# Attention in groups of four units with three pairs of score banks

## The edit

TensorE now runs the scores of four units and directly behind them the values of the same four. The score banks become three pairs (`ps_s`, six banks), and the accumulator and the bank of the small jobs become one each. The values of the first batch go through the six score banks and are read by VectorE (even chunks) and ScalarE (odd chunks) before the loop.

```diff
                                                    twice[:, 4 * k + j, :, :].rearrange("p a d -> p (a d)"), ident[:, :])
                     last.then_inc(x_tr, 1)
 
-    RING = 4
+    GROUP, SLOTS, RING = 4, 3, 4
     y_hi = m.sb("y_hi", [P, 2, BLK], F16)
     y_lo = m.sb("y_lo", [P, 2, BLK], F16)
     v = m.sb("v", [P, 2, CHUNKS, HEADS, D])
     sig = m.sb("sig", [P, RING, 2, BLK])
     accS = m.sb("accS", [P, 2, BLK])
-    ps_s = [m.ps(f"ps_s{i}", [P, 2, BLK]) for i in range(2)]
-    acc = [m.ps(f"acc{i}", [P, BLK]) for i in range(2)]
-    ps_p = [m.ps(f"ps_p{i}", [P, BLK]) for i in range(2)]
+    ps_s = [m.ps(f"ps_s{i}", [P, 2, BLK]) for i in range(SLOTS)]
+    acc = m.ps("acc", [P, BLK])
+    ps_p = m.ps("ps_p", [P, BLK])
     qk_mm, sig_ok, pv_mm, p_mm, p_read, o_read = map(m.sem, ("qk_mm", "sig_ok", "pv_mm", "p_mm", "p_read", "o_read"))
+    v0_mm, v0_read = m.sem("v0_mm"), [m.sem(f"v0_read_{engine}") for engine in ("dve", "act")]
+    FIRST = 2 * SLOTS
+
+    def first_bank(c):
+        return ps_s[c % FIRST // 2][:, c % 2, :]
     BLOCKS = BATCH * QB
     SPANS = BLOCKS * PAIRS
     UNITS = SPANS * CHUNKS
-    GROUPS = CHUNKS // 2
-    Y_AT, END_AT, V_AT = 1, 3, 5
-
-    y_done, v_done, jobs = {0: 1}, {c: c + 2 for c in range(CHUNKS)}, CHUNKS + 1
+    GROUPS = CHUNKS // GROUP
+    Y_AT, END_AT, V_AT = 1, 2, 3
+
+    y_done, v_done, jobs = {0: 1}, {}, 1
     for n in range(SPANS):
         if n + 1 < SPANS:
             jobs += 1
@@ -1618,9 +1623,9 @@
             job = 0
 
             def bank():
-                if job >= 2:
-                    pe.wait_ge(p_read, job - 1)
-                return ps_p[job % 2]
+                if job >= 1:
+                    pe.wait_ge(p_read, job)
+                return ps_p
 
             def project_y(n):
                 b, iq, hp = n // (QB * PAIRS), n // PAIRS % QB, n % PAIRS
@@ -1630,6 +1635,13 @@
                 nc.tensor.matmul(dst[:, :], lhsT, x_hi[:, cols], start=True, stop=False)
                 nc.tensor.matmul(dst[:, :], lhsT, x_lo[:, cols], start=False, stop=True).then_inc(p_mm, 1)
 
+            def first_v(c):
+                if c >= FIRST:
+                    pe.wait_ge(v0_read[c % 2], (c - FIRST) // 2 + 1)
+                rhs = w_v[:, :, :].rearrange("p a f -> p (a f)")
+                nc.tensor.matmul(first_bank(c), x_hi[:, c * P:(c + 1) * P], rhs, start=True, stop=False)
+                nc.tensor.matmul(first_bank(c), x_lo[:, c * P:(c + 1) * P], rhs, start=False, stop=True).then_inc(v0_mm, 1)
+
             def project_v(t):
                 dst = bank()
                 rhs = w_v[:, :, :].rearrange("p a f -> p (a f)")
@@ -1646,14 +1658,17 @@
             def scores(u):
                 n, j = divmod(u, CHUNKS)
                 t = n // (QB * PAIRS) * CHUNKS + j
-                if u >= 2:
-                    pe.wait_ge(sig_ok, u - 1)
+                if u == 0:
+                    for reader in v0_read:
+                        pe.wait_ge(reader, CHUNKS // 2)
+                if u >= SLOTS:
+                    pe.wait_ge(sig_ok, u - SLOTS + 1)
                 if j == 0:
                     pe.wait_ge(p_read, y_done[n])
                 for part, (xs, ys) in enumerate(((x_hi, y_hi), (x_hi, y_lo), (x_lo, y_hi))):
                     for h in range(2):
                         rows = slice(h * D, (h + 1) * D)
-                        last = nc.tensor.matmul(ps_s[u % 2][:, h, :], xs[rows, t * P:(t + 1) * P], ys[rows, n % 2, :],
+                        last = nc.tensor.matmul(ps_s[u % SLOTS][:, h, :], xs[rows, t * P:(t + 1) * P], ys[rows, n % 2, :],
                                                 start=part == 0, stop=part == 2)
                 last.then_inc(qk_mm, 1)
 
@@ -1661,25 +1676,24 @@
                 n, j = divmod(u, CHUNKS)
                 b, blk, hp = n // (QB * PAIRS), n // PAIRS, n % PAIRS
                 pe.wait_ge(sig_ok, u + 1)
-                if n % (QB * PAIRS) == 0:
+                if n % (QB * PAIRS) == 0 and b >= 1:
                     pe.wait_ge(p_read, v_done[b * CHUNKS + j])
-                if j == 0 and hp == 0 and blk >= 2:
-                    pe.wait_ge(o_read, blk - 1)
+                if j == 0 and hp == 0 and blk >= 1:
+                    pe.wait_ge(o_read, blk)
                 for h in range(2):
-                    last = nc.tensor.matmul(acc[blk % 2][h * D:(h + 1) * D, :], v[:, b % 2, j, 2 * hp + h, :], sig[:, u % RING, h, :],
+                    last = nc.tensor.matmul(acc[h * D:(h + 1) * D, :], v[:, b % 2, j, 2 * hp + h, :], sig[:, u % RING, h, :],
                                             start=j == 0 and hp == 0, stop=j == CHUNKS - 1 and hp == PAIRS - 1)
                 last.then_inc(pv_mm, 1)
 
             project_y(0)
             job += 1
             for c in range(CHUNKS):
-                project_v(c)
-                job += 1
+                first_v(c)
             for n in range(SPANS):
                 for g in range(GROUPS):
-                    u = n * CHUNKS + 2 * g
-                    scores(u)
-                    scores(u + 1)
+                    u = n * CHUNKS + GROUP * g
+                    for i in range(GROUP):
+                        scores(u + i)
                     if g == Y_AT and n + 1 < SPANS:
                         project_y(n + 1)
                         job += 1
@@ -1689,21 +1703,22 @@
                     if g == V_AT and n // (PAIRS * QB) + 1 < BATCH:
                         project_v(n + CHUNKS)
                         job += 1
-                    if u >= 2:
-                        mix(u - 2)
-                        mix(u - 1)
-            mix(UNITS - 2)
-            mix(UNITS - 1)
+                    for i in range(GROUP):
+                        mix(u + i)
             turn_out(BLOCKS - 1)
 
         @block.scalar
         def _(act):
             act.preload_act_table(ACT.Sigmoid)
+            for c in range(1, CHUNKS, 2):
+                act.wait_ge(v0_mm, c + 1)
+                nc.scalar.activation(v[:, 0, c, :, :].rearrange("p h f -> p (h f)"), first_bank(c), ACT.Copy,
+                                     scale=1.0 / (X_UP * M_UP)).then_inc(v0_read[1], 1)
             for u in range(UNITS):
                 act.wait_ge(qk_mm, u + 1)
                 if u >= RING:
                     act.wait_ge(pv_mm, u - RING + 1)
-                nc.scalar.activation(sig[:, u % RING, :, :], ps_s[u % 2][:, :, :], ACT.Sigmoid,
+                nc.scalar.activation(sig[:, u % RING, :, :], ps_s[u % SLOTS][:, :, :], ACT.Sigmoid,
                                      scale=SCALE / (X_UP * Y_UP)).then_inc(sig_ok, 1)
 
         @block.vector
@@ -1712,30 +1727,31 @@
 
             def split_y(n):
                 dve.wait_ge(p_mm, job + 1)
-                nc.vector.tensor_scalar(y_hi[:, n % 2, :], ps_p[job % 2][:, :], Y_UP / (X_UP * M_UP), None, ALU.mult)
-                dve.drain()
-                nc.vector.scalar_tensor_tensor(y_lo[:, n % 2, :], ps_p[job % 2][:, :], Y_UP / (X_UP * M_UP), y_hi[:, n % 2, :],
+                nc.vector.tensor_scalar(y_hi[:, n % 2, :], ps_p[:, :], Y_UP / (X_UP * M_UP), None, ALU.mult)
+                dve.drain()
+                nc.vector.scalar_tensor_tensor(y_lo[:, n % 2, :], ps_p[:, :], Y_UP / (X_UP * M_UP), y_hi[:, n % 2, :],
                                                ALU.mult, ALU.subtract).then_inc(p_read, 1)
 
             def take_v(t):
                 dve.wait_ge(p_mm, job + 1)
-                nc.vector.tensor_scalar(v[:, t // CHUNKS % 2, t % CHUNKS, :, :].rearrange("p h f -> p (h f)"), ps_p[job % 2][:, :],
+                nc.vector.tensor_scalar(v[:, t // CHUNKS % 2, t % CHUNKS, :, :].rearrange("p h f -> p (h f)"), ps_p[:, :],
                                         1.0 / (X_UP * M_UP), None, ALU.mult).then_inc(p_read, 1)
 
             def take_out(blk):
                 dve.wait_ge(p_mm, job + 1)
                 tiles = resid[:, blk * (BLK // P):(blk + 1) * (BLK // P), :].rearrange("p t d -> p (t d)")
-                nc.vector.scalar_tensor_tensor(tiles, ps_p[job % 2][:, 0:BLK // 2], 0.0, tiles, ALU.max, ALU.add).then_inc(p_read, 1)
+                nc.vector.scalar_tensor_tensor(tiles, ps_p[:, 0:BLK // 2], 0.0, tiles, ALU.max, ALU.add).then_inc(p_read, 1)
 
             def evict(blk):
                 dve.wait_ge(pv_mm, (blk + 1) * PAIRS * CHUNKS)
-                nc.vector.tensor_copy(accS[:, blk % 2, :], acc[blk % 2][:, :]).then_inc(o_read, 1)
+                nc.vector.tensor_copy(accS[:, blk % 2, :], acc[:, :]).then_inc(o_read, 1)
 
             split_y(0)
             job += 1
-            for c in range(CHUNKS):
-                take_v(c)
-                job += 1
+            for c in range(0, CHUNKS, 2):
+                dve.wait_ge(v0_mm, c + 1)
+                nc.vector.tensor_scalar(v[:, 0, c, :, :].rearrange("p h f -> p (h f)"), first_bank(c),
+                                        1.0 / (X_UP * M_UP), None, ALU.mult).then_inc(v0_read[0], 1)
             for n in range(SPANS):
```

## The program it belongs to

```python
q = (q_input.reshape(b * s, f) @ Wq).reshape(b, s, f, h)
k = (q_input.reshape(b * s, f) @ Wk).reshape(b, s, f, h)
v = (q_input.reshape(b * s, f) @ Wv).reshape(b, s, f, h)
qkt = jnp.einsum('bifh,bjfh->bijh', q, k)
attn = jax.nn.sigmoid(qkt * SCALE)
wv = jnp.einsum('bijh,bjfh->bifh', attn, v).reshape(b * s, f * h)
out = jax.nn.relu(wv @ Wo)
...
h = h + _L1_attn_ref(_layernorm(h, axis=-1), Wq, Wk, Wv, Wo)
```

## Where the time went without the edit

| what | us |
|---|---|
| median of 3 runs | 2974.61 |
| the profiled execution: its own time | 2973.81 |
| the profiled execution: its span | 2971.8 |
| TensorE busy, of the span | 2515.9 |
| ScalarE busy | 1599.2 |
| VectorE busy | 868.0 |
| value matmuls (L1669), busy | 991.6 |
| sigmoids (L1706), busy | 992.5 |

### Its profile

The page is one execution under the profiler, slowest core; times in us unless marked ns, Lnnn a source line. Parts: engine busy times, 40 slices in busy tenths (PEclk is TensorE's granted clock), DMA queues, the critical chain, the costliest instruction groups (busy, mean ns, idle before and its releaser), DMA issues. The chain is left out here.

```text
span 2971.8 us, 39066 instructions
## 1 busy us (share of the span) xinstructions
PE 2515.9 (85%) x16063; PEld 1038.0 (35%) x16063; DVE 868.0 (29%) x1627; ACT 1599.2 (54%) x2214; POOL 101.2 (3%) x112
## 2 busy tenths in 40 slices
PE   5533746658499799999999999999999999999856
PEld 3323645547333323233233233233233233233222
DVE  5476767667423520000000000000000000000164
ACT  3548575663255455555555555555555555555422
POOL 5300000000100000000000000000000000000010
PEclk9767767678599899999999999999999999999978
DMA  4212101111000000000000000000000000000001
GB/s 48 28 40 57 30 29 30 29 30 58 8 0 0 13 1 1 1 1 1 1 1 1 1 1 1 1 1 1 1 1 1 1 1 1 1 1 1 4 0 28
DMA packets 54492, 33.66 MB, mean 11 GB/s; under 512 B 17934, under 2 KB 52470, under 8 KB 54070
## 3 DMA queue, kind: packets, MB, share of 16 engines
q1 hardware_dynamic: 51254, 26.32, 3.2%
q0 software_dynamic: 3072, 4.98, 1.5%
HBM read 26.83 MB, written 4.46 MB: 11 GB/s over the span
## 5 line engine op out<-in xcount | busy, mean ns | idle before, releaser
L1706 ACT ACTIVATE sigmoid_attention_sig<-sigmoid_attention_ps_s 128x1024 f32<-128x1024 f32 x1024 | 992.5, 1021 | 767.4 <-PE sigmoid_attention_ps_s L1656 767.4
L1669 PE MATMUL sigmoid_attention_acc<-sigmoid_attention_sig,sigmoid_attention_v 128*64 128x512 f32 x4096 | 991.6, 605 | 0.0
L1669 PEld LDWEIGHTS sigmoid_attention_acc<-sigmoid_attention_sig,sigmoid_attention_v 128*64 128x64 f32 x4096 | 248.3, 136 | 504.6 <-issue 342.2
L1656 PE MATMUL sigmoid_attention_ps_s<-sigmoid_attention_y_hi,sigmoid_attention_x_hi 64*128 64x512 f16 x2048 | 393.9, 381 | 0.6 <-ACT sigmoid_attention_sig L1706 0.5
L1656 PE MATMUL sigmoid_attention_ps_s<-sigmoid_attention_y_lo,sigmoid_attention_x_hi 64*128 64x512 f16 x2048 | 388.4, 376 | 0.0
L1656 PE MATMUL sigmoid_attention_ps_s<-sigmoid_attention_y_hi,sigmoid_attention_x_lo 64*128 64x512 f16 x2048 | 388.4, 376 | 0.0
L1656 PEld LDWEIGHTS sigmoid_attention_ps_s<-sigmoid_attention_y_hi,sigmoid_attention_x_hi 64*128 64x128 f16 x2048 | 99.0, 93 | 476.3 <-ACT sigmoid_attention_sig L1706 313.1
L1715 DVE TENSOR_SCALAR sigmoid_attention_y_hi<-sigmoid_attention_ps_p 128x512 f16<-128x512 f32 x64 | 44.3, 692 | 743.7 <-PE sigmoid_attention_ps_p L1631 743.7
L1722 DVE TENSOR_SCALAR sigmoid_attention_v<-sigmoid_attention_ps_p 128x512 f32<-128x512 f32 x64 | 43.8, 690 | 524.9 <-PE sigmoid_attention_ps_p L1637 524.5
L1656 PEld LDWEIGHTS sigmoid_attention_ps_s<-sigmoid_attention_y_hi,sigmoid_attention_x_lo 64*128 64x128 f16 x2048 | 99.7, 94 | 121.2
L1052 PE MATMUL state_space_layers_ps_s<-state_space_layers_u,tate_space_layers_turned 128*64 128x64 f32 x1024 | 47.3, 274 | 104.5 <-DVE state_space_layers_u L934 68.9
(11 more groups left out here) (387 smaller groups left out, 2454.9 us busy)
## 6 DMA issues: line engine op xcount, KB each, us to landing
state_space_layers_toep<-kernel_rows SPq DMA_DIRECT2D x32, 512.0 KB, 5.1
parked_resid<-all_resid SPq DMA_DIRECT2D x1, 2048.0 KB, 6.7
state_space_layers_u<-parked_resid SPq DMA_DIRECT2D x1, 2048.0 KB, 7.7
out_h<-end_turned SPq DMA_DIRECT2D x8, 256.0 KB, 3.1
embed_tokens_rows<-in_rows,embed_tokens_index POOLq DMA_INDIRECT x64, 3.6
expert_mixture_w<-in_L_ffn_W SPq DMA_DIRECT2D x6, 64.0 KB
state_space_layers_w_in<-in_L_attn_Wout SPq DMA_DIRECT2D x8, 32.0 KB, 4.0
tate_space_layers_b_left<-in_L_attn_bout SPq DMA_DIRECT2D x1, 256.0 KB, 4.8
```

Of the source, the lines that this page charges most:

```text
L1656: last = nc.tensor.matmul(ps_s[u % 2][:, h, :], xs[rows, t * P:(t + 1) * P], ys[rows, n % 2, :], start=part == 0, stop=part == 2)
L1669: last = nc.tensor.matmul(acc[blk % 2][h * D:(h + 1) * D, :], v[:, b % 2, j, 2 * hp + h, :], sig[:, u % RING, h, :], start=j == 0 and hp = ...
L1706: nc.scalar.activation(sig[:, u % RING, :, :], ps_s[u % 2][:, :, :], ACT.Sigmoid, scale=SCALE / (X_UP * Y_UP)).then_inc(sig_ok, 1)
```

## Timing with the edit

New time over old: 0.9758, so faster.

The changed kernel takes 2904.02 us (median of 4 runs, 2900.6 to 2909.01) against 2976.74 us before (4 runs, 2973.55 to 2979.16). The ratio is 0.9758, with a 95% interval of 0.9736 to 0.9779: 2.4% faster.

The account below looks back on a forecast made before the run. The prediction took TensorE to set the pace of the attention. From 2975 us it took 61 for turns and 5 for the start, and added 8 for the new wait: 2917; it predicted 2915 us, between 2897 and 2940.

Parts of the forecast that it names:

- TensorE sets the pace, and the turns are what can be saved: Attention loop: TensorE takes 3.27 us a two-unit round, ScalarE's sigmoids 1.94; groups of four halve the turns, saving 61 us.
- The size of a turn: TensorE between scores and values: 0.14 us lost going to values, 0.10 back, 0.24 together, times 256 groups.
- The new wait: Fourth unit's scores wait for first unit's sigmoid: needed at 1.96 us, released about 1.93; 0.03 us a group, 8 us added.
- The start of the stage: Values ahead of the loop, read at 0.69 us each by one engine; giving ScalarE eight of sixteen saves about 5 us.
- Single accumulator, single bank of small jobs: Accumulator read behind four units of scores, 2.6 us; single jobs some 6 us apart; neither waits.
- The strongest way to the other side: Each fourth unit's wait drains TensorE, say 0.3 us a group, 77 us, giving about 2986 us; slower was given 0.03.

## Review

### Why the prediction was right

The prediction was 2915 us, in a range of 2897 to 2940 (its terms sum to 2917); the kernel took 2904.02 us. The main cause of the gain is that TensorE, which is busy without a break in this stage, changes its split between row halves (scores) and column halves (values) 256 times there and back instead of 512 times, and each pair of changes costs 0.26 us at the full granted clock of this stretch: 66.4 us of the 72.7.

- **TensorE sets the pace, and the turns are what can be saved.** Right. The prediction read two units of work as ten steps that sum to 3.03 us in a round of 3.27, and put the rest on the turns from scores to values and back. With the order of two units put back alone, and the new banks kept, the kernel took 2969.55 us, 0.9993 of the time before (0.9983 to 1.0002), with rounds of 3.27 us again. With the value matmuls of the kernel before split by rows as the scores are, half of each head's keys left out, the round took 3.01 us and the kernel 2867.09. With float16 values in the kernel before instead, each product made four times to keep the work, and the split unchanged, it took 2960.84, and 0.23 of the 0.26 us stayed. So it is the split that costs; the data type accounts for 0.03 us of it and the banks for nothing. The Trainium skill, in "TensorEngine Tiling (Array Packing)", section "Tiling Modes", says that changing the tiling mode, not just the tile, drains TensorE. The traces agree as far as they reach: they show a cost of 0.26 us for a change and back, and none where the split stays; the drain itself can't be seen in them, as the ends of matmuls are modelled.
- **The size of a turn.** A little small: 0.24 us was read from differences of single rows, 0.26 is measured (6.54 - 6.28 us a group; also 3.27 - 3.01 with the split kept). Over 256 groups that makes 66 us and not 61.
- **The new wait.** With three pairs of banks the fourth unit's scores go into the bank that the first unit's sigmoid must have read. The prediction called this a tie and put 8 us on it as a precaution. It costs nothing: the release comes just as the third unit's last step has run its 0.22 us, and the fourth unit starts on time. This is the term of the sum that was mis-sized most. The tie is real, though: with two pairs of banks instead of three the third unit came 0.64 us late and the fourth 0.25, and the kernel took 3143.79 us.
- **The start of the stage.** Put at 5 us, it fell from 13.8 to 9.9 us in the profiled execution, 3.9 us. The prediction took VectorE's pace of 0.69 us a read for the whole start. It left out two things: the clock, granted at one half for about 6.8 us of the start before and 3.4 after, and the first scores, which now wait for the last read of the values and begin 1.11 us behind the last projection instead of 0.31. In the kernel with only the order put back, the same new start ran at the full clock and took 8.2 us. That the term came out near 5 is in part luck.
- **Single accumulator, single bank of small jobs.** Predicted to cost nothing, and they don't: with them and rounds of two units, the stretch from the first scores to the last took 1744.7 us against 1745.6 before.
- **The strongest way to the other side**, a fourth unit whose wait drains TensorE for 0.3 us a group (2986 us), did not come about; that stall was 0.

With the terms as measured the sum is 2975 - 66 - 4 = 2905 us.

### What to carry to other kernels

Where TensorE alternates between matmuls that split the array differently, count the changes of split and read their cost from the starts of the steps at the seam, not from the busy share, which is full all the while. Batch the work of each kind as far as the buffers between them allow, and work out for each unit of the batch when its buffer comes free: here three pairs of banks just suffice for groups of four, and two would have turned a gain of 2.4% into a loss of over 5%. When both kinds used the same split, the turn from one to the other cost nothing at all, but a round with an unsplit projection then paid more for it, 0.74 us instead of 0.54.

### What the runs showed of the hardware

With the value matmuls split by rows as the scores are, a change of data type from float16 to float32 cost nothing: a step of values began 0.22 us behind the last step of scores, as scores follow scores. A turn to or from unsplit matmuls costs as well: in the changed kernel the step from scores to an unsplit projection was 0.31 us (1507.08 to 1507.39), and so was that from the projection to the values (1507.62 to 1507.93). A weight load that was held back by a semaphore and started only 0.02 us ahead of its matmul cost nothing either where the split stayed (0.22 us from step to step), while at a change of split the same 0.10 us load came with a step of 0.31 us. A hand-over from ScalarE to TensorE took about 0.04 us, an estimate: the sigmoid that began at 1505.56 takes 1.03 us on average, and the load that waited for it started at 1506.63.
